# When GpSimd issues the row scatters of a two-layer attention and expert kernel: four pairs a tile instead of runs of one, two and five

## The diff under test

GpSimd's order in lines 1808 to 1824 is changed. The eight scatters of a tile keep their order and are issued two at a time. A new helper `in_step(t, g)` lets GpSimd wait until VectorE has made the maxima of group g of tile t; past the last tile it does nothing. In turn t the order becomes: `widen`; scatters 4 and 5 of tile t - 3; a wait for the maxima of group 2 of tile t; scatters 6 and 7 of tile t - 3; `power("3")`; the gather; a wait for the maxima of group 3 of tile t; scatters 0 and 1 of tile t - 2; `power4`; a wait for the maxima of group 0 of tile t + 1; scatters 2 and 3 of tile t - 2. The instructions of the other engines are the same.

```diff
--- before.py
+++ after.py
@@ -1805,23 +1805,29 @@
                     pool.wait_ge(S("invT_ps"), nth("invT_ps", t))
                 pool.tensor_copy(inv_wide, inv[:, :].unsqueeze(2).broadcast_to([P, NH, FD])).then_inc(S("inv_wide"), 1)
 
+            def in_step(t, g):
+                if t < NT:
+                    pool.wait_ge(S("nmax"), NG * t + g + 1)
+
             for t in range(NT + 3):
                 if 1 <= t <= NT:
                     widen(t - 1)
                 if t >= 3:
-                    queue_rows(t - 3, TOP1 // 2, TOP1 // 2)
-                if 2 <= t < NT + 2:
-                    queue_rows(t - 2, 0, 1)
+                    queue_rows(t - 3, 4, 2)
+                    in_step(t, 2)
+                    queue_rows(t - 3, 6, 2)
                 if t + 2 < NT:
                     power("3", t + 2)
                 if t + 4 < NT:
                     gather_y0(t + 4)
                 if 2 <= t < NT + 2:
-                    queue_rows(t - 2, 1, 2)
+                    in_step(t, 3)
+                    queue_rows(t - 2, 0, 2)
                 if 1 <= t <= NT:
                     power4(t - 1)
                 if 2 <= t < NT + 2:
-                    queue_rows(t - 2, 3, TOP1 // 2 - 3)
+                    in_step(t + 1, 0)
+                    queue_rows(t - 2, 2, 2)
 
             for j in range(NX1):
                 k, a = j % RING, j % AHEAD
```

## What the kernel has to compute

```python
x = x + _L1_xattn_ref(ctx, ctx, _layernorm(x), fm_w, fm_b, fc_w, fc_b)   # 16 heads, 154 keys
x = x + _L1_ffn_ref(_layernorm(x), ...)

def _L1_ffn_ref(x, ...):                       # 64 experts, 8 for each token
    xf = x.reshape(T, D)
    shared = silu(xf @ Ws_up) @ Ws_down
    aff = xf @ centroids.T
    _, idx = top_k(aff + expert_biases, 8)
    w = sigmoid(take_along_axis(aff, idx, axis=1))
    w = w / (sum(w, axis=-1) + 1e-08)
    ...
    h = silu(einsum('td,edf->etf', xf, W_up))
    y = einsum('etf,efd->etd', h, W_down)
    routed = einsum('etd,te->td', y, cw)       # cw: the weights w, set out over the 64 experts
    return shared + routed
```

## The kernel as it stood

| what | value |
|---|---|
| median of 3 runs | 1124.05 us (1124.02 to 1128.2) |
| profiled execution, its own time | 1123.95 us |
| its span, first to last instruction | 1122.1 us |
| mean granted clock of TensorE | 0.891 |
| busy: PE, DVE, ACT, POOL | 890.2, 564.9, 393.5, 409.0 us |

### One profiled run, no edit

One profiled execution on the slowest core, in us unless ns is written; L12 is line 12 of the kernel. 1 busy time (PEld: TensorE's weight loads), 2 busy tenths in 40 slices (PEclk: granted clock), 3 DMA queues, 4 the chain that ended last, 5 costly groups with the idle time before them and its releaser, 6 DMA issues.

```text
span 1122.1 us, 21301 instructions
## 1 busy us (share of the span) xinstructions
PE 890.2 (79%) x6100; PEld 749.3 (67%) x6100; DVE 564.9 (50%) x1926; ACT 393.5 (35%) x1376; POOL 409.0 (36%) x467
## 2 busy tenths in 40 slices
PE   5899997999999989788889887457777788787700
PEld 4788886899999867566666665256666676666600
DVE  3666666111111247666666665335454444454468
ACT  1222223211111346554444543034444444444400
POOL 3100000411110013555555545635555555555600
PEclk9899998799999969999998988579999888998955
DMA  7122224799999479222222222476666666666488
GB/s 235 66 98 99 98 99 152 256 326 330 318 333 324 136 202 330 98 95 90 87 98 88 89 75 85 174 243 197 192 188 198 191 198 190 191 193 193 137 358 328
DMA packets 126048, 207.00 MB, mean 184 GB/s; under 512 B 13440, under 2 KB 101376, under 8 KB 123904
## 3 DMA queue, kind: packets, MB, share of 16 engines
q1 hardware_dynamic: 101824, 145.01, 40.3%
q0 software_dynamic: 19712, 56.65, 13.9%
q10 hardware_dynamic: 4416, 4.20, 1.1%
HBM read 134.50 MB, written 71.30 MB: 183 GB/s over the span
## 4 chain that ended last, share of the span: by engine, by line
PE 59%; DVE 9%; issue 9%; another core or an unknown queue 8%; ACT 7%; DMA 3%; POOL 3%; DVEq 1%; SPq 0%; POOLq 0%; ACTq 0%
PE PS L725 10%; PE PS L960 10%; PE PS L967 6%; PE PS L735 5%; PE PS L945 4%; PE PS L598 3%; DVE R L1702 3%; ACT R L1138 3%; PE PS L616 3%; POOL queue L1793 3%; PE PS L847 2%; PE PS L800 2%; PE PS L810 2%; PE PS L789 2%
## 5 line engine op out<-in xcount | busy, mean ns | idle before, releaser
L1830 POOL DMA_INDIRECT routed<-Q,idx_y x192 | 186.8, 973 | 151.7 <-ACT Q L1217 83.6
L960 PEld LDWEIGHTS PS<-Q 128*128 128x128 f32 x768 | 123.4, 210 | 97.7 <-ACT Q L1203 75.2
L960 PE MATMUL PS<-Q 128*128 128x128 f32 x768 | 135.1, 303 | 65.6 <-ACT Q L1203 57.7
L1793 POOL DMA_INDIRECT queue<-Q,slot x128 | 126.0, 984 | 90.9 <-DVE slot L1548 59.2
L1138 ACT ACTIVATE R<-PS,nmax 128x154 f32<-128x154 f32 x256 | 108.4, 546 | 64.3 <-DVE nmax L1470 58.0
L1665 DVE COPY Q<-R 128x256 f32 x192 | 60.4, 314 | 139.0 <-PE PS L960 55.1
L967 PE MATMUL PS<-R,Q 128*128 x384 | 125.2, 410 | 4.6 <-issue 2.2
L725 PEld LDWEIGHTS PS<-R 128*128 128x128 f32 x1024 | 121.2, 195 | 4.4 <-issue 2.8
L725 PE MATMUL PS<-R 128*128 128x128 f32 x1024 | 121.9, 278 | 1.9 <-DMA R<-in_down 0.8
L1209 ACT ACTIVATE Q<-PS 128x128 f32<-128x128 f32 x192 | 53.5, 279 | 125.9 <-PE PS L960 65.8
L1203 ACT ACTIVATE Q<-PS 128x256 f32<-128x256 f32 x192 | 74.3, 387 | 62.0 <-PE PS L945 39.8
(11 more groups left out here) (269 smaller groups left out, 1617.1 us busy)
## 6 DMA issues: line engine op xcount, KB each, us to landing
Q<-queue SPq DMA_DIRECT2D x192, 192.0 KB
R<-in_gate_up SPq DMA_DIRECT2D x32, 1024.0 KB
R<-in_down SPq DMA_DIRECT2D x32, 512.0 KB
R<-routed SPq DMA_DIRECT2D x16, 1024.0 KB, 18.3
queue<-pads SPq DMA_DIRECT2D x16, 768.0 KB, 3.6
R<-in_W_up SPq DMA_DIRECT2D x16, 512.0 KB
R<-in_W_down SPq DMA_DIRECT2D x8, 1024.0 KB
routed<-R SPq DMA_DIRECT2D x32, 128.0 KB
```

The source lines that it names most:

```text
L960: i = pe.matmul(bank(2 + p)[:, 0:P], w_now[:, p, c, :], x1T[:, p, c, :], start=(c == 0), stop=(c == KC - 1))
L1793: pool.indirect_dma_start(out=queue1, out_offset=bass.IndirectOffsetOnAxis(ap=slot1[:, t * TOP1 + k:t * TOP1 + k + 1], axis=0), in_=pay[:, ...
L1830: pool.indirect_dma_start(out=routed1, out_offset=bass.IndirectOffsetOnAxis(ap=idx_y[:, a:a + 1], axis=0), in_=y1[:, k], in_offset=None).t ...
```

## On the chip

The kernel now needs 3.0% less time.

The changed kernel took 1088.33 us (median of 6 runs, 1087.42 to 1090.83) beside 1125.97 us of the kernel before (6 runs, 1122.16 to 1128.2): a ratio of 0.9696, 95% interval 0.967 to 0.9722. Its profiled execution took 1090.01 us, 33.9 less than the one of before that the sum was made against; by the medians of six runs the gain is 37.6. The forecast was 1093 us; the time lies in its range and on the forecast's side of the rivals.

What follows compares the result with a forecast made beforehand. It took PE, 59% of the chain, as the bound, its marks held back by runs of scatters. (1.9 + 0.7 - 0.2) x 12 = 28.8 us plus 1.9 for the last tile: 1123.95 - 30.7 = 1093 us, range 1080 to 1115.

Steps and rivals of the forecast that it cites:

- The holder: GpSimd's run of four scatters holds PE's marks; lines 1476 and 1145 restart 1.98 to 2.02 us after the last.
- the scatters are not the cause: Rival: PE's dense stretch makes the stall, which stays where it is; 1124 us, chance 0.08.
- Pair D: Scatters 4 and 5, behind `widen`: VectorE's wait falls from 2.17 to 0.36 us, ScalarE's from 2.46 to 0.6.
- The sum a tile: Second-stage tile: 1.9 us saved on the stall, 0.7 on the clock, 0.2 given back by the moved pairs.
- Costed at nothing: GpSimd's new waits cost nothing, as its 13.9 us of work a tile fits a 16.5 us period.
- sign of being wrong: Signs: PE waits over 1.3 us behind scatters 0 to 3; `rstd4` or `inv_wide` as releaser of VectorE or PE.
- The run of three: Gather and two scatters beside transposes: line 1145 waited 1.51 us, against 0.75 without the gather; costs up to 0.76 us.
- Partial: Rival: scatters 0 to 3, or gather with 0 and 1, hold PE's marks in every tile; 1112 us, chance 0.12.
- slower: Rival: any pair beside dense PE work holds the marks, costing 2.1 us each for two pairs; 1144 us, chance 0.08.
- pairs B and C: Scatters 0 and 1 behind group 3's maxima, 2 and 3 behind next group 0's; moved pairs cost 0.2 us a tile.
- the run is cut in the middle by its own victim: Scatters 6 and 7 wait for group 2's maxima, behind line 1476, so cannot issue before the late marks come.
- wait A: GpSimd's wait for the maxima of group 2, ahead of scatters 6 and 7, cutting the run of four.

Runs made afterwards that it cites:

- e5: Kernel before with scatters 4 to 7 of every tile replaced by GpSimd fills of some 1.3 us; period 16.35 us.
- e6: Kernel before with scatters 4 to 7 of every tile left out and nothing in their place; period 15.97 us.
- e9: Changed kernel without the wait for the maxima of group 2; the other two waits stay; ratio 0.9856 to the kernel before.
- e1: Changed kernel with its new order but without the three waits for the maxima; ratio 1.0013 to the kernel before.
- e10: Changed kernel without the wait for the maxima of group 3, ahead of scatters 0 and 1; ratio 0.9722 to the kernel before.
- e12: Changed kernel with only the wait for the maxima of group 2 left; ratio 0.9742 to the kernel before.
- e3: Changed kernel with scatters 4 to 7 together behind the wait for the maxima of group 2; ratio 1.0199 to the kernel before.
- e2: Kernel before, its order kept, with one wait for the maxima of group 2 between scatters 5 and 6; ratio 1.0126.

## Afterwards

### Why the prediction was right, point by point

**The holder.** The step that made the run of scatters the holder rested on a constant distance of 2 us. That the scatters are the cause, e5 and e6 show: fills in place of four scatters take both stalls away. The rival that the scatters are not the cause falls with them. That the marks are late, and not PE's work, the tile of before shows: PE went on past lines 810 and 818 to line 874 at 663.76, yet the two lines start only at 665.75 and 665.78.

```profile
663.76 0.20 PE L874 MATMUL PS<-key_r,key_l 2*128 2x64 f16 x1
```

The constant distance holds in the kernel before, but not in general. In e9 the two lines are released 0.44 us behind the start of the fourth scatter, 1.71 us behind that of the third, so "2 us behind the last scatter" is no rule:

```profile
491.16 0.97 POOL L1793 DMA_INDIRECT queue<-Q,slot  x1 [0.30 <-issue]
...
492.43 0.97 POOL L1793 DMA_INDIRECT queue<-Q,slot  x1 [0.30 <-issue]
492.87 0.69 DVE L1476 COPY R<-PS 128x512 f32<-128x512 f32 x1 [1.38 <-remote]
```

**Pair D.** Forecast: 0.36 us left of VectorE's wait and 0.6 of ScalarE's. Measured in the tile above: 0.25 and 0.51, and the marks came 1.69 us behind the second scatter, not 2.0.

**The sum a tile.** 1.9 + 0.7 - 0.2 = 2.4 us forecast, 2.43 measured; 1.9 for the last tile, 2.07 measured. How much is stall and how much clock no run separates by itself. An estimate comes from e1, which stalls like the kernel before: three of its twelve periods had a clock of 1.00 and took 17.94 to 18.05 us, 18.01 on the mean, one of them this:

```profile
462.30:480.34 18.04, 14.86 (x129) 11.39 (x129) 12.88 (x36) 9.68 (x42) 10.61 (x13) 1.00 0.25 89
```

Against the 16.34 us of the kernel after that leaves 1.7 us for the stall, and 18.86 - 18.01 = 0.85 us for the clock; the prediction had 1.9 and 0.7. PE's busy time fell by 14.84 / 12 = 1.24 us a period with the clock at 1.00, but not all of that was on the path.

**Costed at nothing.** GpSimd's waits cost next to nothing: the table of waits has one row of the kind that the prediction named as a sign of being wrong, VectorE's line 1508 waiting for `rstd4` once, for 0.6 us, behind the last of the twelve periods, and none for `inv_wide`; and the kernel with all three waits is as fast as those with two.

**The run of three.** The 1.72 us of line 1145 behind gather and pair B is what the row of 1.51 us led me to expect, though it also meets the sign of being wrong (over 1.3 us behind pair B). The three periods with 1.72 us or more take 17.19 us on the mean, the nine others 16.50: 0.69 us, near the 0.76 I bounded it by, and 0.17 us a tile over all twelve, near the 0.2 I took. The run alone doesn't cost that much: in e10 gather and pair B stand as a run of three in each tile that has a gather, and the period is 16.27 us.

**The rivals.** Partial and slower both put a price on pairs B and C. e10 to e12 refute that in this order: taking out either tie, or both, makes nothing faster. That e3 and e2 are slower shows that the danger was real elsewhere: there the long string behind a wait for the maxima costs more than the wait cures.

**What failed.** One step was too simple: "the run is cut in the middle by its own victim". It reads as if that cut were the change. e2 makes just this cut and is 1.3% slower; e1 makes just the new order and gains nothing. Both together give nearly all of the gain (e12): the wait ends the run behind scatter 5, and the order takes scatter 0 away from behind 6 and 7 and puts power and gather between them. Which part of the new order it is, no run shows. I had treated this part of the diff as a side matter. And the two other waits, to which I gave a small cost, have hardly a use beside wait A: the "three tied pairs" are one tied pair that counts, and two that bring half of the gain only where it is missing (e9).

**The size.** 33.9 us against 30.7. The periods and the last tile account for 31.2. The other 2.5 us came in the third stage, to which the prediction gave nothing; no run shows why it is shorter, or whether it is in other executions. That the sum a tile comes out within 0.03 us is in part luck: by the estimate above its stall is some 0.2 us too large and its clock some 0.15 too small.

**Open.** What in the chip holds PE's marks while GpSimd's scatters follow each other. Neither the number of issues nor the place alone decides: e12's last period has four scatters in a row behind wait A, and no gather, and costs little. First its timeline, the first and the last of the four, then its row of that period:

```profile
638.52 0.97 POOL L1793 DMA_INDIRECT queue<-Q,slot  x1 [3.11 <-DVE nmax L1470]
...
642.35 0.97 POOL L1793 DMA_INDIRECT queue<-Q,slot  x1 [0.30 <-issue]
```

The table by stretch:

```profile
629.68:646.33 16.65, 14.82 (x129) 11.39 (x129) 11.55 (x32) 9.68 (x42) 8.97 (x11) 1.00 0.26 96
```

### What to carry to other kernels

When two engines that wait for different PE instructions start within hundredths of a microsecond of each other, look for what let both go: here a string of scatters issued by GpSimd, which the wait table calls "remote". Break such a string where the consumer's own progress can pace it, and look at the whole string that the wait then releases, since a wait in front of a longer string made it worse in e2 and e3. One well-placed wait did nearly all of this. With half of the scatters left out, in the order of before, the period is 15.97 us against 16.34; by that estimate, between two chips, some 12 x 0.37 = 4.4 us, 0.4%, are left to win in these periods from the place of those four scatters.

### What I had not expected of the hardware

The hold depends on the scatters being there and not on how much they carry: with a sixth of the columns VectorE's wait was 2.03 us, as against 2.10 with all. It is there behind two scatters as well (1.69 us from the second one to the release), only too short to matter. And the clock adds to its cost: with the same 1548 matmul records PE was busy 178 us at a clock of 1.00, and 201 us in e3, at 0.87.
